# A vision tower on one core: identity products beside the real work, an embedding split in two phases, and an identity matrix loaded by itself

## The chip, the core and the metric

The kernel is one program on one NeuronCore of a Trainium2 chip. The core has five engines that run side by side and meet through semaphores: TensorE (PE: matrix products and transposes, results in the eight PSUM banks), VectorE (DVE), ScalarE (ACT), GpSimd (POOL) and SyncE (SP), which here only issues DMAs. The metric is the device time of one execution in microseconds, lower is better.

## What is computed

Sixteen 96x96 images are cut into 36 patches of 768 numbers, embedded into 192 features, given a class token and positions (37 tokens an image, 592 in all), and sent through four layers. Each layer adds an attention and a feed-forward part to `h`, each on a layer norm of `h`.

```python
h = tok(x, W, class_emb, pos_emb)                     # patches @ W, class token, + positions
h = h + L0_attn(layernorm(h))   # stage A: linear attention, elu(q)+1, elu(k)+1
h = h + L0_ffn(layernorm(h))    # stage B: softmax attention, q/k/v with a top-2 low-rank mixture
h = h + L1_attn(layernorm(h))   # stage C: attention, softmax over the queries, norms on q and k
h = h + L1_ffn(layernorm(h))    # stages D, D2: attention and MLP in a large and a small branch
h = h + L2_attn(layernorm(h))   # stage E: attention with a polynomial for exp
h = h + L2_ffn(layernorm(h))    # stage F: product of int8 values
h = h + L3_attn(layernorm(h))   # stages G, G2: softmax attention and a norm of its own
h = h + L3_ffn(layernorm(h))    # stage H and the tiles after it: 8 experts, top-2, gelu
```

All products run in float32 except the int8 one of stage F (bf16 on chip).

## The kernel before

The 16 images are two halves (called `q` 0 and 1 in the code, eight images or 296 tokens each). Every stage is cut into phases (`T` transposes the normed `xn`, `F` makes queries and keys, `S` scores, `W` values, `X` transposes the exponentials, `O` the weighted sum, `Z` transposes it, `P` projects back; others belong to one stage). `PHASES` lists a half's phases, and the string `ORDER` says at each step which half goes next. `SCHEDULE` is the result, and every engine walks it in this one order: a phase of one half runs on TensorE while ScalarE, VectorE and GpSimd work at the other half's previous phase. Within an engine nothing overtakes. An "AO1" below means stage A, phase O, half 1.

Each product goes into a PSUM bank as a "job". `start_job` waits until the bank's last job was read out (`bank_read`), `end_job` reports the bank filled, and `wait_evacuated` waits until another engine has read named jobs out. After each `P` phase VectorE adds the result to `h` (L963) and takes mean and variance (L869 to L880), GpSimd makes the reciprocal root (L558, L565), and ScalarE writes `xn` (L687, `normalise`). Then `T` transposes `xn` (L1379), and ScalarE (L711) and VectorE (L895) copy the result to `nT`, which `F` reads (L1398).

At sixteen places of the program (`IDLE_T`, `IDLE_R`, `IDLE_O`, `IDLE_CUM`, `IDLE_SLOT`, `IDLE_ROWS`) TensorE multiplies the 128x128 identity with itself into a bank that nobody reads before it is overwritten (`keep_busy`, L1365; `IDLE_ROWS` at L1716). In all the places together these are 202 products. The profile counts two matmul instructions for each float32 product, as for all others.

The start. SP issues the loads of the embedding weights and of the four patch blocks, then waits until VectorE has zeroed some tensors (`zeroed`), and issues small loads, the parameters (L455), and the weights of the stages. ScalarE issues one load of all constants, the identity among them (L675). The phase ("tok", "P") of a half does two things: 24 products of patches and weights into two banks (jobs `tokT`, L1470), which ScalarE copies to `oT` (L740, L741), and six transposes back to rows (jobs `tok`, `blocks_back`, L1387), to which VectorE adds the positions. Before the first of these copies ScalarE waits for `zeroed`, the parameters and the constants.

The end. Stage H picks two experts for each token (phases G and C), rows are stored to DRAM and gathered by expert, and 17 tiles of 128 rows go through the experts' two products (L1442, L1445 and L1455), before the results are scattered, fetched and added.

## Time and profile before

| | us |
|---|---|
| median of three runs | 540.48 |
| the three runs | 540.10, 540.48, 542.89 |
| the profiled execution, its device time | 541.57 |
| its span, first to last instruction | 539.8 |
| TensorE busy with products in it | 469.7 (87%) |
| VectorE, ScalarE, GpSimd busy | 261.8, 174.2, 89.0 |

The profiled execution is 1.09 us over the median and 1.77 us over its own span. Its mean granted TensorE clock is 0.915 of full speed. The clock has two levels in its rows: 1.00 (2.4 GHz) and 0.50 (1.2 GHz). A timeline row gives start, duration, engine, line, operation, output and inputs, and shapes; "x6" are six instructions merged, and the bracket tells how long the engine stood idle before and what ended that.

### The profile page before, as it was taken

What the parts mean: (1) busy time and instruction counts of PE and PEld (TensorE: products, weight loads), DVE (VectorE), ACT (ScalarE), POOL (GpSimd) and SP (SyncE); (2) the same over time, 40 slices, a digit from 0 to 9 for tenths busy, and PEclk for the clock granted to TensorE, in tenths of its full rate; (3) what the DMA queues carried; (4) which work ended last, traced back from release to release, by engine and by line L of the source; (5) the groups of instructions that cost most, each with busy time, mean ns of one, the idle gap of its engine ahead of it and who ended that gap; (6) DMA issues with size and microseconds to landing.
All of it is one profiled execution on the core that took longest, in us unless ns stands there. A gap on an engine that the chain in (4) does not pass through costs nothing.

```text
span 539.8 us, 9339 instructions
## 1 busy us (share of the span) xinstructions
PE 469.7 (87%) x3640; PEld 399.4 (74%) x3640; DVE 261.8 (48%) x718; ACT 174.2 (32%) x427; POOL 89.0 (16%) x154
## 2 busy tenths in 40 slices
PE   3679897998989898999999998899799867999970
PEld 4656685788867687978775878688688766999960
DVE  3147735544638527765362657577656611222212
ACT  0123313421243334444373441554221122233320
POOL 1040010001101110101100002410012376122220
PEclk9789859999989869999999999899967888899995
DMA  8920000000011000000000720044511035894003
GB/s 296 266 59 2 0 1 1 1 1 2 1 43 44 1 1 1 2 2 1 0 1 0 211 54 2 0 134 131 177 35 34 14 102 160 272 284 147 10 0 101
DMA packets 19431, 35.01 MB, mean 65 GB/s; under 512 B 2819, under 2 KB 12963, under 8 KB 19194
## 3 DMA queue, kind: packets, MB, share of 16 engines
q1 hardware_dynamic: 16906, 30.74, 19.3%
q0 software_dynamic: 1632, 2.59, 1.7%
q10 hardware_dynamic: 850, 1.09, 0.6%
q8 instruction: 29, 0.48, 0.4%
q14 instruction: 14, 0.11, 0.1%
HBM read 32.03 MB, written 3.13 MB: 65 GB/s over the span
## 4 chain that ended last, share of the span: by engine, by line
PE 76%; DVE 11%; issue 5%; ACT 3%; DMA 3%; SPq 1%; ACTq 1%; POOL 0%; POOLq 0%; DVEq 0%
PE bank L1418 11%; PE bank L1365 8%; PE bank L1455 7%; PE bank L1624 6%; PE bank L1398 6%; PE bank L1442 4%; PE bank L1711 4%; PE bank L1670 3%; PE bank L1445 3%; PE bank L1685 3%; PE bank L1657 2%; PE bank L1407 2%; PE bank L1640 1%; PE bank L1379 1%; PE bank L1470 1%
## 5 line engine op out<-in xcount | busy, mean ns | idle before, releaser
L558 POOL TENSOR_TENSOR rstd<-rstd_tmp,minus_half 111x3 f32<-111x3 f32 x20 | 17.2, 859 | 323.4 <-DVE rstd_tmp L880 323.4
L1418 PE MATMUL bank<-arena 96*111 96x192 f32 (+1 forms) x320 | 60.1, 340 | 0.0
L1418 PEld LDWEIGHTS bank<-arena 96*111 96x111 f32 (+1 forms) x320 | 55.2, 184 | 2.7 <-issue 2.4
L1365 PE MATMUL bank<-constants 128*128 128x128 f32 x380 | 54.7, 311 | 0.0
L1365 PEld LDWEIGHTS bank<-constants 128*128 128x128 f32 x380 | 53.1, 224 | 1.6 <-issue 1.0
L1398 PE MATMUL bank<-nT,arena 96*96 96x296 f32 (+1 forms) x144 | 41.4, 434 | 3.8 <-DVE nT L895 2.5
L1455 PE MATMUL bank<-arena,et 128*128 128x192 f32 x204 | 40.9, 355 | 3.0 <-ACT et L838 3.0
L1455 PEld LDWEIGHTS bank<-arena,et 128*128 128x128 f32 x204 | 36.0, 205 | 5.7 <-ACT et L838 3.8
L1624 PE MATMUL bank<-arena,qT 96*64 96x222 f32 (+1 forms) x320 | 37.0, 389 | 2.9 <-ACT qT L774 2.1
L917 DVE TENSOR_TENSOR vblk<-bank,constants 111x384 f32<-111x384 f32 x40 | 21.8, 555 | 32.7 <-PE bank L1418 24.3
L1398 PEld LDWEIGHTS bank<-nT,arena 96*96 96x96 f32 (+1 forms) x144 | 23.9, 170 | 16.8 <-issue 6.5
L1624 PEld LDWEIGHTS bank<-arena,qT 96*64 96x64 f32 (+1 forms) x320 | 24.4, 137 | 13.3 <-issue 2.3
L687 ACT ACTIVATE xn<-h,minus_mean_rstd,rstd 111x192 f32<-111x192 f32 (+1 forms) x48 | 22.6, 535 | 33.4 <-POOL minus_mean_rstd L565 33.4
L838 ACT ACTIVATE et<-bank,parameters 128x128 f32<-128x128 f32 x48 | 13.2, 381 | 45.8 <-PE bank L1445 45.8
L1442 PE MATMUL bank<-et,arena 128*128 128x128 f32 x204 | 26.0, 275 | 1.0 <-issue 0.8
L1711 PE MATMUL bank<-arena,oT 96*111 96x192 f32 (+3 forms) x108 | 21.9, 355 | 4.8 <-ACT oT L757 4.0
L908 DVE TENSOR_TENSOR arena<-bank,constants 96x1776 f32<-96x1776 f32 x8 | 16.0, 2002 | 19.5 <-PE bank L1398 12.7
L1442 PEld LDWEIGHTS bank<-et,arena 128*128 128x128 f32 x204 | 24.3, 192 | 1.2 <-issue 1.2
L725 ACT ACTIVATE arena<-bank,constants 96x296 f32<-96x296 f32 x48 | 19.9, 506 | 12.0 <-PE bank L1398 7.8
L1711 PEld LDWEIGHTS bank<-arena,oT 96*111 96x111 f32 (+3 forms) x108 | 18.0, 178 | 7.4 <-ACT oT L757 5.7
L1657 PEld LDWEIGHTS bank<-vblk,et 111*37 111x37 f32 (+1 forms) x640 | 19.5, 125 | 5.4 <-issue 4.3
L780 ACT ACTIVATE arena_e<-arena_e 101x444 f32<-101x444 f32 x24 | 13.7, 573 | 30.0 <-DVE arena_e L925 30.0
(261 smaller groups left out, 790.1 us busy)
## 6 DMA issues: line engine op xcount, KB each, us to landing
arena<-in_w SPq DMA_DIRECT2D x17, 576.0 KB, 4.6
arena<-in_w SPq DMA_DIRECT2D x17, 384.0 KB
arena<-in_w SPq DMA_DIRECT2D x34, 96.0 KB
arena<-in_patches SPq DMA_DIRECT2D x4, 606.0 KB, 8.3
arena<-in_c SPq DMA_DIRECT2D x2, 576.0 KB, 10.9
arena<-in_wpack SPq DMA_DIRECT2D x2, 576.0 KB
arena<-in_wpack SPq DMA_DIRECT2D x1, 1152.0 KB
arena<-in_wpack SPq DMA_DIRECT2D x1, 1008.0 KB
```

Of the source, the lines that this page charges most:

```text
L558: link(g.tensor_tensor(rstd[0:GR, a], rtmp[0:GR, a], mhalf[0:GR, a], ALU.pow))
L687: ins = sc.activation(dst, src, ACT.Identity, scale=rstd[0:m, r:r + 1], bias=nmr[0:m, r:r + 1])
L725: ins = sc.activation(kblk[q][0][:, :, x], src, ACT.Copy, scale=mask[:, x:x + 1])
L917: v.tensor_tensor(vblk[:, 2 * p:2 * p + 2].rearrange("p i g r e -> p (i g) r e")[:, :, :, 0:HD], src, m, ALU.mult).then_inc(*freed(j))
L1365: mm(PS[b][:, 0:128], ident, ident, start=True, stop=True)
L1398: last = mm(o, w(seg, k, col + 96 * s, 96), nt(k, j[1], q)[0:96 + k], start=(k == 0), stop=(k == 1 and not lora))
L1418: last = mm(o, nrep[q][k][0:96 + k, im], w(n + "_qkv", k, 2 * D, D), start=(k == 0), stop=(k == 1 and n != "B"))
L1442: mm(hidden(m), w1b[j % WSETS][:, 128 * m:128 * m + 128], xT[j % 2][:, 0], start=(m < 2), stop=False)
L1455: last = mm(PS[4 + j % 2][:, 0:D], hT[j % 2][:, m], w2b[j % WSETS][:, m], start=(m == 0), stop=(m == MT - 1))
L1624: last = mm(ps[GAP * i:GAP * i + m, HH * TOK * s:HH * TOK * s + HH * TOK], qT[s][:, TOK * im:TOK * im + m], kblk[q][s][:, im % Q8].rearran ...
L1657: last = mm(ps[GAP * pr:GAP * pr + m, VW * i + gw * g:VW * i + gw * (g + 1)], et[q][:, g, TOK * (im - Q8 * q):TOK * (im - Q8 * q) + m], vb ...
L1711: last = mm(ps[0:block_rows(b), D * i:D * i + D], oT[k][0:96 + k, columns(b)], wp, start=(k == 0), stop=(k == 1))
```

## The change

The embedding's phase of a half is split: ("tok", "E") makes the 24 products and their copies, ("tok", "P") the six transposes back. The order at the start becomes E0, P0, E1, AT0, P1 (before: E0 and P0, E1 and P1, AT0). On all engines the loops follow.

The identity (columns 0 to 127 of the constants) is loaded by a DMA of its own ahead of the rest, and TensorE waits for that one at P0, and for the rest before AF0. ScalarE waits for the parameters and the constants only ahead of stage A's first `normalise`, no longer ahead of its first copy.

Identity products are added at 16 places, 74 in all. Before stage A's queries of half 0 (3), AO1 (4), the expansion "dx" of stage B (5 and 3), BF1 (5), CS0 (8), CP0 (8), FP0 (5), GZ1 (4), GP1 (10), both gate phases of stage H (3 each), both expert-bias products "eb" (3 each), 3 more at the start of the expert tiles (15 for 12), and 4 behind the first tile's transposes. In the gate phases of stage H the wait for `nT` now stands ahead of the bias product (L1524), which ran before it until now.

```diff
-IDLE_CUM, IDLE_SLOT, IDLE_ROWS = 9, 6, 12
-PHASES = ([("tok", "P")]
+IDLE_CUM, IDLE_SLOT, IDLE_ROWS = 9, 6, 15
+IDLE_DX, IDLE_AD, IDLE_S, IDLE_P, IDLE_Q, IDLE_Z, IDLE_BACK = (5, 3), 5, 8, 8, 5, 4, 10
+PHASES = ([("tok", "E"), ("tok", "P")]
...
-            act.dma_start(cst[:], consts).then_inc(loaded["consts"], 16)
+            act.dma_start(ident, consts[:, 0:128]).then_inc(loaded["ident"], 16)
+            act.dma_start(cst[:, 128:], consts[:, 128:]).then_inc(loaded["consts"], 16)
...
             act.wait_ge(zeroed, ZEROED)
-            act.wait_ge(loaded["params"], 16)
-            act.wait_ge(loaded["consts"], 16)
...
+                if (n, ph) == ("A", "T") and q == 0:
+                    act.wait_ge(loaded["params"], 16)
+                    act.wait_ge(loaded["consts"], 16)
+                if (n, ph) == ("tok", "E"):
...
+                if (n, ph) == ("tok", "P"):
                     if q == 0:
-                        pe.wait_ge(loaded["consts"], 16)
+                        pe.wait_ge(loaded["ident"], 16)
                     wait_evacuated(*[("tokT", c) for c in cs])
...
                 if (n, ph) == ("A", "F"):
+                    if q == 0:
+                        keep_busy(("q", n, q, 0), 3)
+                        pe.wait_ge(loaded["consts"], 16)
...
                 if (n, ph) == ("A", "O"):
+                    if q == 1:
+                        keep_busy(("o", n, cs[0]), 4)
...
                 if (n, ph) == ("H", "G"):
+                    keep_busy(("gate", n, q), 3)
                     ps = start_job(("gate", n, q))
                     hg = prm("h_gate").rearrange("p (k e) -> p k e", k=3)
+                    wait_evacuated(("nT", n, q, 0), ("nT", n, q, 1))
                     mm(ps[0:GR, 0:OB * NE], ones[:, 0:GR], ...)
-                    wait_evacuated(("nT", n, q, 0), ("nT", n, q, 1))
...
+                    keep_busy(("dx", q), IDLE_DX[q])
                     wait_evacuated(("dT", q))
...
+                    if (n, q) == ("C", 0):
+                        keep_busy(("p", n, cs[0]), IDLE_P)
                     wait_evacuated(*[("oT", n, q, s) for s in range(2)])
...
             turn_x(0)
+            for _ in range(4):
+                mm(PS[7][:, 0:128], ident, ident, start=True, stop=True)
```

TensorE at the start of the program, before (x24 are the embedding products, "constants,oT" the transposes back, "constants,xn" stage A's transposes):

```order
L1470 MATMUL bank<-arena 96x148 x24
L1387 MATMUL bank<-constants,oT 111x96 x4
L1387 MATMUL bank<-constants,oT 74x96 x2
L1470 MATMUL bank<-arena 96x148 x24
L1387 MATMUL bank<-constants,oT 111x96 x4
L1387 MATMUL bank<-constants,oT 74x96 x2
L1379 MATMUL bank<-constants,xn 96x111 x2
L1379 MATMUL bank<-constants,xn 96x74
L1379 MATMUL bank<-constants,xn 96x111 x2
L1379 MATMUL bank<-constants,xn 96x74
```

And now:

```order
L1473 MATMUL bank<-arena 96x148 x24
L1390 MATMUL bank<-constants,oT 111x96 x4
L1390 MATMUL bank<-constants,oT 74x96 x2
L1473 MATMUL bank<-arena 96x148 x24
L1382 MATMUL bank<-constants,xn 96x111 x2
L1382 MATMUL bank<-constants,xn 96x74
L1382 MATMUL bank<-constants,xn 96x111 x2
L1382 MATMUL bank<-constants,xn 96x74
L1390 MATMUL bank<-constants,oT 111x96 x4
L1390 MATMUL bank<-constants,oT 74x96 x2
L1368 MATMUL bank<-constants 128x128 x3
L1401 MATMUL bank<-nT,arena 96x296 x4
```

The second half's embedding products now stand right behind the first half's transposes back, its own transposes back behind stage A's, and three identity products follow.

ScalarE at the start, before:

```order
L675 DMA constants<-in_consts 128x1248
L740 ACT_TABLE_LOAD [waits loaded_consts,bank0_filled,loaded_params]
L740 ACTIVATE oT<-bank 96x148 [waits zeroed]
L741 ACTIVATE oT<-bank 96x148
L740 ACTIVATE oT<-bank 96x148 [waits bank1_filled]
L741 ACTIVATE oT<-bank 96x148
L740 ACTIVATE oT<-bank 96x148 [waits bank4_filled]
```

And now:

```order
L676 DMA constants<-in_consts 128x128
L677 DMA constants<-in_consts 128x1120
L743 ACT_TABLE_LOAD [waits bank0_filled]
L743 ACTIVATE oT<-bank 96x148 [waits zeroed]
L744 ACTIVATE oT<-bank 96x148
L743 ACTIVATE oT<-bank 96x148 [waits bank1_filled]
L744 ACTIVATE oT<-bank 96x148
```

The table load and the first copy wait no longer for parameters and constants; that wait stands at the first L689 (L687 before).

TensorE between stage A's products of keys and values ("arena_e,x_y") and its phase O of half 1 ("arena,qT"), before:

```order
L1499 MATMUL bank<-arena_e,x_y 96x102 x16
L1513 MATMUL bank<-arena,qT 64x102 x2
L1513 MATMUL bank<-arena,qT 37x102 x2
L1513 MATMUL bank<-arena,qT 64x102 x2
L1513 MATMUL bank<-arena,qT 37x102 x2
```

And now:

```order
L1506 MATMUL bank<-arena_e,x_y 96x102 x16
L1368 MATMUL bank<-constants 128x128 x4
L1522 MATMUL bank<-arena,qT 64x102 x2
L1522 MATMUL bank<-arena,qT 37x102 x2
L1522 MATMUL bank<-arena,qT 64x102 x2
L1522 MATMUL bank<-arena,qT 37x102 x2
```

Four identity products stand where TensorE reached a wait for the masked products.

TensorE at CZ0 (the row "constants,x_y" x8) and CP0 ("arena,oT"), before:

```order
L1371 MATMUL bank<-constants,x_y 96x101 x8
L1711 MATMUL bank<-arena,oT 111x192 x4
L1711 MATMUL bank<-arena,oT 74x192 x2
L1624 MATMUL bank<-arena,qT 64x222 x2
L1624 MATMUL bank<-arena,qT 37x222 x2
```

And now:

```order
L1374 MATMUL bank<-constants,x_y 96x101 x8
L1368 MATMUL bank<-constants 128x128 x8
L1734 MATMUL bank<-arena,oT 111x192 x4
L1734 MATMUL bank<-arena,oT 74x192 x2
L1642 MATMUL bank<-arena,qT 64x222 x2
L1642 MATMUL bank<-arena,qT 37x222 x2
```

Eight identity products stand between the transposes and the projection that waits for their copies.

## Rows read from the trace of the kernel before

**Rows 1.** The page: granted clock in 40 slices, and the chain's shares by engine.

```profile
PEclk9789859999989869999999999899967888899995
...
PE 76%; DVE 11%; issue 5%; ACT 3%; DMA 3%; SPq 1%; ACTq 1%; POOL 0%; POOLq 0%; DVEq 0%
```

**Rows 2.** Timeline, TensorE, 8 to 64 us: start, duration, operation [idle before <-releaser].

```profile
20.81 1.35 PE L1387 MATMUL bank<-constants,oT 96*111 96x96 f32 x6 [4.88 <-ACT oT L741]
21.96 7.68 PE L1470 MATMUL bank<-arena 128*96 128x148 f32 x48
...
31.50 0.72 PE L1379 MATMUL bank<-constants,xn 111*96 111x111 f32 x6 [0.45 <-ACT xn L687]
34.02 3.17 PE L1398 MATMUL bank<-nT,arena 96*96 96x296 f32 x8 [1.80 <-DVE nT L895]
...
49.30 2.18 PE L1398 MATMUL bank<-nT,arena 96*96 96x296 f32 x8
...
61.70 2.43 PE L1513 MATMUL bank<-arena,qT 96*64 96x102 f32 x32 [0.91 <-DVE arena L1152]
```

**Rows 3.** The same view, all engines, 0 to 45 us: ScalarE and VectorE.

```profile
18.54 1.28 ACT L740 ACT_TABLE_LOAD   x1 [18.54 <-DMA parameters<-in_params]
...
33.30 0.46 DVE L895 COPY nT<-bank 96x296 f32<-96x296 f32 x1
```

**Rows 4.** Patch loads by line: issue min/median/max ns, first and last start; landing.

```profile
L448 SPq DMA_DIRECT2D arena<-in_patches x4: 416/518/652, 1.3 to 2.9; - x4
...
DMA to landing us min/median/max: 6.7/8.3/9.6
```

**Rows 5.** Stretches, embedding products alone: length, busy (instructions), granted clock, DMA share, GB/s.

```profile
21.90:24.80 2.90, 2.84 (x12) 0.50 1.01 246
```

**Rows 6.** The same view, identity products alone.

```profile
76.50:79.40 2.90, 2.90 (x15) 0.50 0.00 0
142.60:146.80 4.20, 4.20 (x38) 1.00 0.00 0
```

**Rows 7.** Timeline, all engines, 58 to 84 us.

```profile
67.50 4.15 PE L1711 MATMUL bank<-arena,oT 96*111 96x192 f32 x12 [0.60 <-issue]
70.41 0.56 DVE L963 TENSOR_TENSOR h<-bank,h 111x384 f32<-111x384 f32 x1 [3.01 <-PE bank L1711]
...
74.84 1.41 ACT L687 ACTIVATE xn<-h,minus_mean_rstd,rstd 111x192 f32<-111x192 f32 x3
...
76.21 4.19 PE L1365 MATMUL bank<-constants 128*128 128x128 f32 x22
```

**Rows 8.** Timeline, all engines, 144 to 206 us.

```profile
150.82 4.91 PE L1624 MATMUL bank<-arena,qT 96*64 96x222 f32 x32 [2.15 <-ACT qT L774]
...
157.71 5.39 PE L1418 MATMUL bank<-arena 96*111 96x192 f32 x32
...
183.54 2.51 PE L1711 MATMUL bank<-arena,oT 96*111 96x192 f32 x12 [2.25 <-ACT oT L757]
...
185.99 6.20 PE L1624 MATMUL bank<-arena,qT 96*64 96x222 f32 x32
...
192.12 8.82 PE L1418 MATMUL bank<-arena 96*111 96x192 f32 x32
```

**Rows 9.** Timeline, TensorE, 180 to 222 us.

```profile
217.17 3.25 PE L1624 MATMUL bank<-arena,qT 96*64 96x222 f32 x32
```

**Rows 10.** Timeline, all engines, 329 to 357 us.

```profile
333.22 0.66 PE L1695 MATMUL bank<-w_bf,n_quant 96*111 96x192 bf16 x6
```

**Rows 11.** Timeline, all engines, 384 to 432 us.

```profile
391.96 1.35 PE L1387 MATMUL bank<-constants,oT 96*111 96x96 f32 x6 [2.86 <-issue]
...
392.80 1.42 ACT L687 ACTIVATE xn<-h,minus_mean_rstd,rstd 111x192 f32<-111x192 f32 x3 [3.60 <-POOL minus_mean_rstd L565]
...
397.20 0.68 PE L1379 MATMUL bank<-constants,xn 111*128 111x111 f32 x6
```

**Rows 12.** Stretches, identity products alone, columns as in rows 5.

```profile
399.70:423.40 23.70, 14.62 (x72) 0.73 0.08 21
```

More of the change, by code:

```diff
@@ L112 @@
           + [("H", p) for p in ("T", "G", "C")])
-ORDER = ("01000010101101101010110010000101010101010010100110110111001010011011010101011001001010100110110110101001010100110110010111")
+ORDER = ("0010100010101101101010110010000101010101010010100110110111001010011011010101011001001010100110110110101001010100110110010111")
 SCHEDULE, _at = [], [0, 0]
@@ L132, in phase_jobs @@
     if n == "tok":
-        return [("tokT", c) for c in cs] + [("tok", c) for c in cs]
+        return [("tokT" if ph == "E" else "tok", c) for c in cs]
     if ph == "T":
@@ L355, in freed @@
             return bank_read[where[j][0]], 1
-        loaded = {n: sem(f"loaded_{n}") for n in ["consts", "params", "tokw", "bup", "fc2w", "w8", "b2e"]
+        loaded = {n: sem(f"loaded_{n}") for n in ["ident", "consts", "params", "tokw", "bup", "fc2w", "w8", "b2e"]
                   + [f"patch{c}" for c in range(PAIRS // 2)] + ["positions"] + [a for a, _ in LOADS]}
@@ L735, in _ @@
                 kind = KIND.get(n)
-                if n == "tok":
+                if (n, ph) == ("A", "T") and q == 0:
+                    act.wait_ge(loaded["params"], 16)
+                    act.wait_ge(loaded["consts"], 16)
+                if (n, ph) == ("tok", "E"):
                     for c in range(2 * q, 2 * q + 2):
@@ L1111, in _ @@
                 cs, ps = range(2 * q, 2 * q + 2), range(P8 * q, P8 * q + P8)
-                if n == "tok":
+                if (n, ph) == ("tok", "P"):
                     for c in cs:
@@ L1461, in _ @@
                 cs, ps8 = range(2 * q, 2 * q + 2), range(P8 * q, P8 * q + P8)
-                if n == "tok":
+                if (n, ph) == ("tok", "E"):
                     for c in cs:
@@ L1471, in _ @@
                         end_job(("tokT", c), last)
+                if (n, ph) == ("tok", "P"):
                     if q == 0:
-                        pe.wait_ge(loaded["consts"], 16)
+                        pe.wait_ge(loaded["ident"], 16)
                     wait_evacuated(*[("tokT", c) for c in cs])
@@ L1517, in _ @@
                 if ph == "Z":
+                    if (n, q) == ("G", 1):
+                        keep_busy(("oT", n, q, 0), IDLE_Z)
                     wait_evacuated(*[("o", n, c) for c in cs])
@@ L1547, in _ @@
                     end_job(("eT", q), last)
+                    keep_busy(("eb", cs[0]), 3)
                     if q == 0:
@@ L1608, in _ @@
                 if ph == "F" and n != "A":
+                    if (n, q) == ("B", 1):
+                        keep_busy(("k", n, q, 0), IDLE_AD)
                     wait_evacuated(("nT", n, q, 0), ("nT", n, q, 1))
@@ L1615, in _ @@
                 if ph == "S":
+                    if (n, q) == ("C", 0):
+                        keep_busy(("s", n, 0), IDLE_S)
                     wait_evacuated(*[(a, n, q, s) for s in range(2) for a in "kq"])
@@ L1688, in _ @@
                     if q == 0:
+                        keep_busy(("int", cs[0]), IDLE_Q)
                         pe.wait_ge(wconv, 1)
@@ L1697, in _ @@
                 elif (n, ph) in (("D2", "P"), ("G", "P")):
+                    if (n, q) == ("G", 1):
+                        keep_busy(("back", n, cs[0]), IDLE_BACK)
                     wait_evacuated(*[("f2" if n == "D2" else "oT",) + ((q, s) if n == "D2" else (n, q, s)) for s in range(2)])
@@ L1702, in _ @@
                 elif ph == "P" and n in KIND:
+                    if (n, q) == ("C", 0):
+                        keep_busy(("p", n, cs[0]), IDLE_P)
                     wait_evacuated(*[("oT", n, q, s) for s in range(2)])
```

## The prediction, made before the changed kernel ran

> **What bounds the kernel now.** I read the page's chain first: 76% of it is TensorE, so the time is mostly TensorE's own row of work, and what counts is how fast that row runs and where it has holes [rows 1]. The page's clock line says next that it doesn't always run at full speed: the slices at 54 to 81 us, 175 to 202 us and 391 to 432 us lie lowest inside the work. Third, the timeline shows what stands ahead of each fall. TensorE had been idle 4.88 us at the start, 0.91 us before 61.70 (right behind narrow products), 2.15 us before 150.82, 2.25 us before 183.54 and 2.86 us before 391.96, and each time what follows runs slow [rows 2, 8, 11]. Two runs of the same work show what half clock costs: 32 score instructions take 6.20 us against 3.25, 32 value instructions 8.82 against 5.39 [rows 8, 9]. So a hole costs twice: itself, which the chain may need anyway, and the slow stretch behind it.
>
> **An identity product.** 38 instructions (19 products) fill 4.20 us at clock 1.00, so one product is 0.22 us; 15 instructions (7.5 products) fill 2.90 us at clock 0.50, 0.39 us [rows 6]. With the ends of a group I take 0.235 and 0.41. The 74 added ones are 17.4 us at full clock and 30.3 us at half. They cost nothing as long as a group is shorter than the hole it stands in.
>
> **The start, E0 to AT0.** E0 ends at 15.93 (20.81 less the idle 4.88). ScalarE was held by the parameters until 18.54, then came the table load of 1.28 us and four copies [rows 2, 3]. Now the table load waits for E0's first bank only and hides behind its second, and the last two copies need about 0.6 us (from 19.82 to 20.81 four copies and the hand-over took 1.0). P0 then starts at 16.5 and E1 at 17.2 instead of 21.96. The patches are no hindrance: issues start at 1.3 to 2.9 us and land at most 9.6 us later, by 12.5 [rows 4]. That is 4.8 us. E1 ran its first 12 instructions at half clock in 2.84 us, and the other 36 in the remaining 4.84 [rows 2, 5]; with only 0.6 us of hole ahead it should keep full clock, 1.3 us less. AT0 then comes 6.1 us sooner than 31.50. Parameters and constants are there by then, since the parameters arrived at 18.54. I take **-6.1** (bounds -4.8 and -6.6). The small load of the identity costs nothing if it lands by 16.5; the whole constants must have landed by 18.54 even now.
>
> **AF0.** P1 moves behind AT0, so VectorE copies `nT` (at 33.30 now, 1.1 us after AT0's end) without P1's tokens ahead of it [rows 3]. AF0 then waits for P1 (0.8) and the three products (0.7) instead of the 1.80 us idle: -0.3. At full clock its first 8 instructions need 2.18 instead of 3.17 us: -1.0 [rows 2]. Against this, P1 no longer fills the way from E1 to AT0: a hole of about 1.9 us (now 0.65 and 0.45 around P1) that nothing fills, as long as the ones that the clock fell behind. If it falls, AT0, P1 and the three products lose 1.5 us. I take **-0.6** (bounds +0.5 and -1.8).
>
> **AO1 to BT1.** Four products are 0.94 us in a hole of 0.91: no cost, and TensorE is dense where it fell [rows 2]. From 61.70 on nearly everything ran at half clock, up to 79.5. AP1 begins at 67.50 and VectorE starts on its first bank at 70.41; from there ScalarE has `xn` ready at 76.25, 5.84 us on engines that this clock doesn't touch [rows 7]. At full clock the first bank takes 1.45 instead of 2.91, and the 5.8 us from 61.70 to 67.50, half products and half hand-overs, shrink by about 1.4. `xn` is ready at 73.4. The eleven products that stood there already end at 80.4 now, 4 us behind `xn`; at full clock they need 2.6 and end with it. BT1 moves from 80.24 to 73.5: **-6.8** if the clock holds, 0 if not. Stage B's other 13 products (1.18, 0.70, 1.18 us) go into waits for copies; I take 0, bound 2.7 at half clock with the holes half filled.
>
> **CS0 and CP0.** Eight products (1.88 us) into 2.15 and 2.25. Behind the first, the scores need 3.25 instead of 4.91: **-1.7**. Behind the second, 6.20 becomes 3.25 and 8.82 becomes 5.39: **-6.4** [rows 8, 9]. Who is late next? DT0 needs a norm of about 6 to 8 us behind CP0's first bank, ready near 192.5; TensorE gets there at 194.4 at best. So it isn't.
>
> **FP0.** Here no hole stands in the timeline: L1695 at 333.22 carries no idle time [rows 10]. Five products push FP0 and EP1 back, and both feed norms that later phases wait for: **+1.2** (bounds 0 and +2.1).
>
> **GZ1, GP1 and stage H.** Ten products are 2.35 us in 2.86; GP1 starts at 391.96 either way. At full clock it and the next ten products end at 395.1, and `xn` is ready at 394.2, so HT0 comes at 395.1 instead of 397.20: **-2.1** [rows 11]. In stage H 72 instructions of 36 products took 14.62 us at a mean clock of 0.73; at full clock 8.5 [rows 12]. VectorE's selection chain covers most of the difference. The added twelve products and the bias product behind its wait cost up to 1.5. Together **-1.0** (bounds +1.5 and -4). At the tiles 3 and 4 products: **+0.3** (0 to +0.7).
>
> **A rule against it.** Transposes in the stretch at 391.96 took 1.35 us at half clock, so transposes do follow the clock [rows 11]. The Trainium skill ("TensorE: Matmul & The Clock Gate", Part 4: PE-mode transpose) says that the full clock doesn't engage for transposes, since they don't count as activity the same way. By that rule AO1's four products would be followed by too little, and the -6.8 be lost (first rival). The same page (Part 1) has the watch free-running against the program, by which the places of the falls differ between runs.
>
> **Sum.** -6.1 -0.6 -6.8 -1.7 -6.4 +1.2 -2.1 -1.0 +0.3 = -23.2. A run that is shifted this far will have a fall or two at other holes, such as the one at AT0; one short stretch cost 1.7 above, and I add that once: -21.5. The profiled execution took 541.57, so 520.1; it stands 1.09 over the median, so **519** on the scale of the 540.48.
>
> **Rivals.**
> 1. *The clock falls at AO1 or soon behind it all the same*, as narrow products and transposes follow. For it: before 61.70 the idle was only 0.91, so the work around it counts too. Against it: the same kinds at 43 to 49 us kept full clock. 519 + 6.8 = 526 (524 to 531). Chance 0.27.
> 2. *All falls are gone*, no new one comes, and stage H pays more: 519 - 1.7 - 1.2 - 3 - 1.5 (FP0 hidden) = 511.6 (508 to 514). Chance 0.13.
> 3. *The products hold nothing and only the start gains*: CS0 and CP0 fall as before, 541.57 - 6.1 - 1.1 + 2.7 = 537 (531 to 537.7). Chance 0.10.
> 4. *Slower: the products are reached at half clock*, after holes ahead of them, and overrun. 30.3 us of products stand in holes that take at most 16 (8.2 of it at AO1, CS0, CP0 and GP1, the rest my estimate for the small ones), so 14 us land on TensorE's row, less 6.1 at the start: 548. It decides once more than 6 of the 14 us are real while nothing else is won. Against it: most groups stand where the profile has 1.00. Chance 0.02.
> 5. *Nothing measurable*: 3 and 4 cancel. Chance 0.03.
>
> The forecast's own case (514 to 525) has 0.45. The range 510 to 531 takes in it, the first rival and most of the second. About 0.5% (2.7 us) is what a measurement of this kernel can tell from no change: faster 0.94, same 0.04, slower 0.02.
>
> **What would show it.** E1 starting near 17.2 and AT0 near 25.4; no idle time over 0.3 at AO1, CS0 and CP0; granted clock 1.00 from AO1 to BT1 and from CP0 to DT0; L1695 a good microsecond behind EZ1; HT0 within 3.2 us of GP1's start. Wrong would be a half-clock stretch over 10 us anywhere, or `nT`, `xn` or `kblk` late where TensorE now waits.

## The result, and the profile after

| | before | changed |
|---|---|---|
| median, us | 540.29 (10 runs, 538.09 to 546.16) | 521.02 (10 runs, 516.00 to 524.97) |
| ratio, 95% interval | | 0.9621 (0.9576 to 0.9666) |
| profiled execution, device time | 541.57 | 518.60 |
| its span | 539.8 | 516.9 |
| its mean granted clock | 0.915 | 0.961 |

The change takes 19.3 us off the median, and 23.0 off the profiled execution. The forecast was 519 on the scale of the median and 520.1 on that of the profile. The time of one and the same kernel follows its granted clock: of the changed kernel's executions the 516.0 one had a mean clock of 0.963, the 524.97 one 0.951, and one of 526.79, which stands outside the ten of the table, 0.948. This spread matters below. The intervals of the ratios leave out executions over 1.5% above the fastest of the same kernel, which for kernels that spread widely cuts into the very falls in question, so medians and lists below are of all executions.

The page of the changed kernel's profile (for [rows 1]):

```profile
span 516.9 us, 9637 instructions
...
PE 465.9 (90%) x3788; PEld 400.0 (77%) x3788; DVE 261.3 (51%) x718; ACT 174.3 (34%) x427; POOL 89.0 (17%) x154
...
PEclk9999989989999999999999999899988987999995
...
PE 80%; DVE 10%; issue 4%; ACT 3%; DMA 2%; ACTq 1%; POOL 0%; SPq 0%; POOLq 0%; DVEq 0%
```

The deep slices around 60 to 80 us and 180 to 200 us are gone from the clock line, and most of what low clock is left stands in stage H and the tiles. TensorE is busy for 3.8 us less than before, though it runs 148 instructions more. The other 19.1 of the 22.9 us are idle time that has gone: at the start, and in holes that now hold products.

Its timeline, TensorE, the start (for [rows 2, 3]; L1473 is the embedding, L1390 the transposes back, L1382 the phases T, L1368 identity products, L1401 the queries):

```profile
16.71 0.76 PE L1390 MATMUL bank<-constants,oT 96*111 96x96 f32 x6 [0.65 <-ACT oT L744]
17.31 6.24 PE L1473 MATMUL bank<-arena 128*96 128x148 f32 x48
25.42 0.72 PE L1382 MATMUL bank<-constants,xn 111*96 111x111 f32 x6 [1.87 <-ACT xn L689]
...
26.55 0.86 PE L1368 MATMUL bank<-constants 128*128 128x128 f32 x6
27.25 2.18 PE L1401 MATMUL bank<-nT,arena 96*96 96x296 f32 x8
```

The idle 4.88 us ahead of P0 are 0.65, E1 takes 6.24 us and not 7.68, and AT0 starts 6.08 us sooner. The new hole ahead of AT0, 1.87 us, is there as forecast, and in this execution the clock stayed up behind it.

The same view around AO1 (L1522) and AP1 (L1734), up to BT1 (L1382 at 64.77), for [rows 2, 7]:

```profile
52.24 1.16 PE L1368 MATMUL bank<-constants 128*128 128x128 f32 x8
53.33 1.66 PE L1522 MATMUL bank<-arena,qT 96*64 96x102 f32 x32
...
57.75 2.18 PE L1734 MATMUL bank<-arena,oT 96*111 96x192 f32 x12 [0.60 <-ACT oT L760]
...
62.32 2.62 PE L1368 MATMUL bank<-constants 128*128 128x128 f32 x22
64.77 0.68 PE L1382 MATMUL bank<-constants,xn 111*96 111x111 f32 x6
```

Every row has its full-clock length: 1.66 for 2.43, 2.18 for 4.15, 2.62 for 4.19. BT1 comes 15.47 us sooner. 8.50 of that were there at AM0, and the rest, 6.97, was won from AO1 on.

The same view at CS0 (L1642 at 138.72), CP0 (L1734 at 169.74) and behind it, for [rows 8]:

```profile
136.41 1.97 PE L1368 MATMUL bank<-constants 128*128 128x128 f32 x16
138.72 3.22 PE L1642 MATMUL bank<-arena,qT 96*64 96x222 f32 x32 [0.33 <-ACT qT L777]
...
167.34 1.97 PE L1368 MATMUL bank<-constants 128*128 128x128 f32 x16
169.74 2.21 PE L1734 MATMUL bank<-arena,oT 96*111 96x192 f32 x12 [0.43 <-ACT oT L760]
171.88 3.25 PE L1642 MATMUL bank<-arena,qT 96*64 96x222 f32 x32
175.06 5.48 PE L1421 MATMUL bank<-arena 96*111 96x192 f32 x32
180.38 0.68 PE L1382 MATMUL bank<-constants,x_y 111*96 111x111 f32 x6
```

The holes of 2.15 and 2.25 us are 0.33 and 0.43 (the prediction's sign was none over 0.3), and the scores and values behind CP0 take 3.25 and 5.48 instead of 6.20 and 8.82.

A place where a short fall is new, one where the change pays, and one where it is repaid: BP0 (110.72), FP0 (L1714, for [rows 10]), GP1 and HT0 (for [rows 11]).

```profile
110.72 3.85 PE L1734 MATMUL bank<-arena,oT 96*111 96x192 f32 x12 [0.60 <-ACT oT L760]
...
312.13 0.87 PE L1374 MATMUL bank<-constants,x_y 101*96 101x101 f32 x8 [1.18 <-DVE x_y L1168]
312.84 1.30 PE L1368 MATMUL bank<-constants 128*128 128x128 f32 x10
313.98 0.66 PE L1714 MATMUL bank<-w_bf,n_quant 96*111 96x192 bf16 x6
...
372.69 0.77 PE L1390 MATMUL bank<-constants,oT 96*111 96x96 f32 x6 [0.60 <-issue]
...
375.56 0.68 PE L1382 MATMUL bank<-constants,xn 111*128 111x111 f32 x6
```

The five products of FP0 stand in the open and cost 1.14 us. HT0 follows GP1 after 2.87 us, where it was 5.24. The twelve instructions at 110.72 took 3.85 us, where the same twelve took 2.18 at 57.75: a fall in stage B that the profile of before didn't have at this place.

Stretches of the changed kernel: length, busy time by engine, granted clock, DMA share, GB/s. The fourth is stage H's work up to the tiles (for [rows 12]).

```profile
52.20:64.80 12.60, 11.35 (x109) 10.10 (x108) 9.55 (x31) 4.85 (x10) 2.65 (x5) 1.00 0.01 1
...
64.80:138.70 73.90, 71.49 (x566) 59.38 (x564) 38.41 (x85) 22.52 (x52) 4.25 (x6) 0.95 0.01 1
...
169.70:180.40 10.70, 10.66 (x77) 9.35 (x78) 4.01 (x13) 4.73 (x10) 2.55 (x6) 1.00 0.00 0
...
375.60:404.50 28.90, 27.91 (x214) 25.91 (x211) 19.78 (x74) 6.11 (x13) 5.70 (x10) 0.88 0.13 33
```

Set against the forecast, term by term (starts of the same rows in the two profiles):

| term | forecast | measured |
|---|---|---|
| start, up to AT0 | -6.1 | -6.08 |
| AT0 to AM0 (the term AF0) | -0.6 | -2.42 |
| AO1 to BT1 | -6.8 | -6.97 |
| CS0 | -1.7 | -1.69 |
| CP0 to DT0 | -6.4 | -6.59 |
| FP0 | +1.2 | +1.14 |
| GP1 to HT0 | -2.1 | -2.38 |
| stage H | -1.0 | -1.66 |
| tiles | +0.3 | +0.34 |
| new falls | +1.7 | +3.35 (1.68 at 70 us, 1.67 at 111 us) |
| sum | -21.5 | -22.97 (the spans differ by 22.96) |

### The profile page after: what moved, and what is told of

Read it like the earlier page. It is cut to its first block, busy times and chain, and to the rows that moved or that the text cites. A ratio compares the mean times of both kernels' runs of the same rounds, so it can differ in the third digit from the quotient of the medians.

```text
span 516.9 us, 9637 instructions
## 1 busy us (share of the span) xinstructions
PE 465.9 (90%) x3788; PEld 400.0 (77%) x3788; DVE 261.3 (51%) x718; ACT 174.3 (34%) x427; POOL 89.0 (17%) x154
## 3 DMA queue, kind: packets, MB, share of 16 engines
q10 hardware_dynamic: 994, 1.09, 0.6%
## 4 chain that ended last, share of the span: by engine, by line
PE 80%; DVE 10%; issue 4%; ACT 3%; DMA 2%; ACTq 1%; POOL 0%; SPq 0%; POOLq 0%; DVEq 0%
PE bank L1421 10%; PE bank L1368 9%; PE bank L1458 8%; PE bank L1401 7%; PE bank L1642 6%; PE bank L1445 5%; PE bank L1734 4%; PE bank L1688 4%; PE bank L1448 3%; PE bank L1703 3%; PE bank L1473 3%; PE bank L1675 3%; PE bank L1410 2%; PE bank L1658 2%; PE bank L1382 1%
## 5 line engine op out<-in xcount | busy, mean ns | idle before, releaser
L1368 PE MATMUL bank<-constants 128*128 128x128 f32 x514 | 66.2, 285 | 0.0
L1368 PEld LDWEIGHTS bank<-constants 128*128 128x128 f32 x514 | 62.7, 199 | 2.0 <-issue 1.1
L1421 PE MATMUL bank<-arena 96*111 96x192 f32 (+1 forms) x320 | 56.8, 327 | 0.0
L1421 PEld LDWEIGHTS bank<-arena 96*111 96x111 f32 (+1 forms) x320 | 52.2, 175 | 2.3 <-issue 2.1
L1401 PE MATMUL bank<-nT,arena 96*96 96x296 f32 (+1 forms) x144 | 41.4, 434 | 0.8 <-DVE nT L898 0.8
L689 ACT ACTIVATE xn<-h,minus_mean_rstd,rstd 111x192 f32<-111x192 f32 (+1 forms) x48 | 22.6, 536 | 39.1 <-POOL minus_mean_rstd L566 39.1
L1401 PEld LDWEIGHTS bank<-nT,arena 96*96 96x96 f32 (+1 forms) x144 | 24.2, 172 | 13.5 <-issue 3.2
L1642 PE MATMUL bank<-arena,qT 96*64 96x222 f32 (+1 forms) x320 | 32.4, 354 | 1.0 <-DVE arena L911 0.7
L1642 PEld LDWEIGHTS bank<-arena,qT 96*64 96x64 f32 (+1 forms) x320 | 22.3, 125 | 9.0 <-issue 2.6
L783 ACT ACTIVATE arena_e<-arena_e 101x444 f32<-101x444 f32 x24 | 13.7, 573 | 29.9 <-DVE arena_e L928 29.9
L1734 PE MATMUL bank<-arena,oT 96*111 96x192 f32 (+3 forms) x108 | 21.2, 349 | 2.8 <-ACT oT L760 2.8
L841 ACT ACTIVATE et<-bank,expert_b 128x128 f32<-128x128 f32 x54 | 14.9, 375 | 25.1 <-PE bank L1448 25.1
```

The lines of the kernel that those rows point to most:

```text
L689: ins = sc.activation(dst, src, ACT.Identity, scale=rstd[0:m, r:r + 1], bias=nmr[0:m, r:r + 1])
L841: sc.activation(hT[b][:, m], PS[2 * b + m % 2][:, TILE * (m // 2):TILE * (m // 2) + TILE], ACT.Gelu, bias=bias[:, m:m + 1]).then_inc(gelu_ ...
L1368: mm(PS[b][:, 0:128], ident, ident, start=True, stop=True)
L1401: last = mm(o, w(seg, k, col + 96 * s, 96), nt(k, j[1], q)[0:96 + k], start=(k == 0), stop=(k == 1 and not lora))
L1421: last = mm(o, nrep[q][k][0:96 + k, im], w(n + "_qkv", k, 2 * D, D), start=(k == 0), stop=(k == 1 and n != "B"))
L1642: last = mm(ps[GAP * i:GAP * i + m, HH * TOK * s:HH * TOK * s + HH * TOK], qT[s][:, TOK * im:TOK * im + m], kblk[q][s][:, im % Q8].rearran ...
```

## The experiments

The profile fits the forecast closely. But a fit of two single executions doesn't show that each term has the cause that I gave it. The theory to be tested: a hole of 1 to 3 us makes the clock fall behind it, and the products stop that, each at its own place. The rivals: the falls are a matter of where a hole lies in an execution, so that products at one place may be worth little; or the start alone moves the program off its bad places.

**The start alone** (all 74 products taken out of the changed kernel), and **the products alone** (the old embedding phase, load and waits).

```diff
# start_only: every added keep_busy(...) and the four products after turn_x(0) gone
-IDLE_CUM, IDLE_SLOT, IDLE_ROWS = 9, 6, 15
+IDLE_CUM, IDLE_SLOT, IDLE_ROWS = 9, 6, 12
# products_only
-PHASES = ([("tok", "E"), ("tok", "P")]
+PHASES = ([("tok", "P")]
...
-            act.dma_start(ident, consts[:, 0:128]).then_inc(loaded["ident"], 16)
-            act.dma_start(cst[:, 128:], consts[:, 128:]).then_inc(loaded["consts"], 16)
+            act.dma_start(cst[:], consts).then_inc(loaded["consts"], 16)
...
+            act.wait_ge(loaded["params"], 16)
+            act.wait_ge(loaded["consts"], 16)
```

> The changed start (two phases of the embedding, identity loaded by itself, ScalarE's wait moved) with none of the 74 added identity products and the gate's bias product where it was. Theory (the products hold the clock at their places): the start's 6 to 8 us are gained and nothing else, the clock falls at AO1, CS0, CP0 and GP1 as before; 532 to 535 us. Rival (the falls only moved away because the program is shifted in time): most falls are gone without any product; 519 to 524 us.

> All 74 added identity products, with the start as before. Theory: 23 less the start's 6 to 8 us are gained, 524 to 528 us, and the clock stays at 1.00 behind AO1, CS0 and CP0. Rival (the shift did it): about 540 us, with falls at the old places.

Measured beside 543.67 us for the kernel before (13 runs): the start alone 536.95 (531.02 to 543.80, 10 runs), ratio 0.9878 (0.9827 to 0.9929). The products alone 526.24 (525.85 to 527.50, 4 runs), ratio 0.9686 (0.9629 to 0.9744). So the products carry most of it (3.1% of the time), and the start two fifths of that (1.2%). The start alone isn't one time but several: 531.0 and 531.3, then 535.1 to 538.1, then four of 543.7 to 543.8, with mean clocks of 0.926, 0.911 to 0.918, and 0.902 or 0.903. The start's gain stands in the one that was profiled (AT0 at 24.68 us). The slower ones have the lower clocks; where they lost the time isn't shown, as none of them was profiled. The kernel with the products but the old start stays within 1.7 us. The profile of the start alone (device time 531.02) has these TensorE rows at CS0 and CP0:

```profile
140.45 6.17 PE L1630 MATMUL bank<-arena,qT 96*64 96x222 f32 x32 [2.15 <-ACT qT L777]
146.55 4.12 PE L1717 MATMUL bank<-arena,oT 96*111 96x192 f32 x12
...
176.33 2.83 PE L1717 MATMUL bank<-arena,oT 96*111 96x192 f32 x12 [2.25 <-ACT oT L760]
179.09 5.93 PE L1630 MATMUL bank<-arena,qT 96*64 96x222 f32 x32
```

Behind the same 2.15 us at CS0 the clock now stayed low for both the scores and the projection (6.17 and 4.12), where [rows 8] have 4.91 and full clock after it. The place is the same, the length of the fall isn't. And at AO1, where I expected a fall as before, the profile has an idle 0.90 us, no products, and no fall.

**One group taken out of the changed kernel**: AO1's four, or CP0's eight.

```diff
# no_ao1
                 if (n, ph) == ("A", "O"):
-                    if q == 1:
-                        keep_busy(("o", n, cs[0]), 4)
# no_cp0
-                    if (n, q) == ("C", 0):
-                        keep_busy(("p", n, cs[0]), IDLE_P)
```

> The changed kernel without the four products ahead of AO1. Theory: a hole of 0.9 us comes back behind narrow products, the clock falls there, and BT1 comes some 7 us later; 526 to 529 us. Rival: the hole was too short to matter, the fall before was chance; 520 to 522 us with clock 1.00 from AO1 to BT1.

> The changed kernel without the eight products ahead of CP0. Theory: the hole of 2.2 us comes back, and the scores and values behind it run at half clock for 6 us or more; 525 to 528 us. Rival: no fall or one short one; 520 to 523 us.

Without AO1's: 519.76 (517.20, 519.32, 520.19, 530.01), ratio 0.9563 (0.9491 to 0.9634). Without CP0's: 520.27 (519.28, 519.29, 521.26, 533.99), ratio 0.9572 (0.9498 to 0.9646). Neither is slower than the changed kernel's 0.9614 to 0.9621, where my theory wanted 526 or so for each. The rows in question, the first from the kernel without AO1's products, the others from the one without CP0's:

```profile
55.58 1.75 PE L1520 MATMUL bank<-arena,qT 96*64 96x102 f32 x32 [0.90 <-DVE arena L1155]
```

```profile
169.79 2.21 PE L1732 MATMUL bank<-arena,oT 96*111 96x192 f32 x12 [2.25 <-ACT oT L760]
171.93 3.25 PE L1642 MATMUL bank<-arena,qT 96*64 96x222 f32 x32
```

The holes of 0.90 and 2.25 us are back to the hundredth, and the work behind them runs at full clock (1.75 and 3.25; 2.43, partly at half clock, and 6.20 in [rows 2, 8]). So a hole doesn't make the clock fall each time. It can: the one execution of four at 530.01 had a mean clock of 0.939, and that at 533.99 one of 0.936, against 0.954 to 0.963 in the others. That these two fell at the hole in question fits their size but isn't shown, since neither was profiled.

**The changed kernel again, and three groups taken out together** (AO1's, CS0's and CP0's, 20 of the 74 products).

```diff
# no_three: no_ao1 and no_cp0, and
-                    if (n, q) == ("C", 0):
-                        keep_busy(("s", n, 0), IDLE_S)
```

> The changed kernel once more, beside its variants on one chip. Both theories: 0.96 of the kernel before. The runs without AO1's and without CP0's products showed no fall there in their profile, though one run in four of each took 10 us and more over the others. Theory as it now stands: a hole doesn't make the clock fall each time but in a part of the executions, and the products take that part away; the changed kernel's runs lie within about 9 us of each other and none 10 us over the median. Rival: such outliers come in it as well.

> The changed kernel without the products at AO1, CS0 and CP0. Theory (each hole is a chance of a fall): a third to a half of the runs lie 6 to 14 us over the lowest ones, the median 2 to 6 us over the changed kernel's. Rival (these three groups do nothing, the shift of the start and the other groups did it): runs and median as the changed kernel's within 1.5 us.

Beside 542.07 for the kernel before (11 runs): the changed kernel 520.50 (519.80 to 524.05, 6 runs), ratio 0.9614 (0.9567 to 0.9660). Without the three groups 525.47, ratio 0.9581 (0.9511 to 0.9651, without the three slowest). All its times, with each one's mean clock:

```
us     518.64  520.55  523.63  527.32  529.18  539.90
clock  0.960   0.955   0.951   0.944   0.943   0.921
```

With the three holes open the kernel can still run in 518.6, and it can take 539.9. Three of the six lie above all eighteen executions of the changed kernel (516.0 to 526.8), three among them. That speaks against the rival, by which the three groups do nothing, though six executions give the size only roughly, and the two ratios' intervals overlap. In the profile of the kernel without the three groups CS0's hole was followed by half clock, CP0's wasn't:

```profile
136.08 4.89 PE L1638 MATMUL bank<-arena,qT 96*64 96x222 f32 x32 [2.15 <-ACT qT L777]
...
168.77 2.21 PE L1728 MATMUL bank<-arena,oT 96*111 96x192 f32 x12 [2.25 <-ACT oT L760]
```

The profiles of all kernels of this study, thirteen with both of the changed kernel, show it place by place. In how many did half clock begin in the hole or within 4 us behind it, where it was open and where products filled it?

| place | idle time of the hole, us | open: half clock behind it | filled: half clock behind it |
|---|---|---|---|
| AT0 (changed start) | 1.87 | 3 of 7 | 0 of 3 |
| AO1 | 0.90 | 2 of 5 | 0 of 8 |
| BP0 | 1.05 and 0.60 | 4 of 10 | 0 of 3 |
| CS0 | 2.15 | 4 of 4 | 0 of 9 |
| CP0 | 2.25 | 2 of 5 | 0 of 8 |
| FP1 | 1.42 | 9 of 10 | 0 of 3 |

So an open hole is a chance of a fall, 24 in 41, and behind a filled one there was none in 34. How large the chance is depends on the place and not only on the hole's length: CS0's was followed by half clock every time, CP0's longer one in two of five. Why, isn't shown. These six are the places where a fall was seen; others stayed at full clock in the profile of before. At AO1, CS0 and CP0 half clock followed 7 of 9 open holes in the three kernels without any added product and 1 of 5 in those with the other groups in place, too few to say more. The times tell the same: their spread goes from 21.3 us to 4.3 with the three groups in (six of each; the changed kernel's twelve earlier executions spread over 10.8). The median goes from 525.5 to 520.5, about 5 us, not the 14.9 that the forecast's terms add up to (6.8 + 1.7 + 6.4), since the profile of before happened to have all three falls.

One program shows the chance by itself. The changed kernel's second profile, TensorE, at the hole ahead of AT0:

```profile
25.95 0.72 PE L1382 MATMUL bank<-constants,xn 111*96 111x111 f32 x6 [1.87 <-ACT xn L689]
...
27.28 1.54 PE L1368 MATMUL bank<-constants 128*128 128x128 f32 x6
```

Against the first profile everything here comes 0.53 us later, with the same 1.87 us hole, and the six identity instructions take 1.54 us instead of 0.86: half clock. The first profile had it at full. The Trainium skill ("TensorE: Matmul & The Clock Gate", Part 1) says that the chip's watch on TensorE runs free of the program and that the same kernel therefore meets it differently in each run. The two profiles agree with that: 0.86 against 1.54 us for the same row.

**FP0 and more holes.** The five products of FP0 taken out; and on top of that the holes left in the profile filled: 7 ahead of AT0, 4 each in BZ0, DZ0 and EZ1, 2 in BP0, 5 more in CO0, 6 in FP1.

```diff
# no_fp0
-                        keep_busy(("int", cs[0]), IDLE_Q)
# more_holes, as well
-IDLE_T = {("B", 1): 11, ...
+IDLE_T = {("A", 0): 7, ("B", 1): 11, ...
-IDLE_O = {("B", 0): 12, ("C", 0): 12, ...
+IDLE_O = {("B", 0): 12, ("C", 0): 17, ...
+IDLE_ZS, IDLE_PS = (("B", 0), ("D", 0), ("E", 1), ("G", 1)), {("B", 0): 2, ("C", 0): 8}
...
+                    else:
+                        keep_busy(("int", cs[0]), 6)
```

> The changed kernel without the five products ahead of FP0. Theory: no hole stands there, so the products push everything behind them back by 1.1 us; by the timeline L1695's phase comes that much sooner after EZ1, and the median is 1 us lower, which the runs' spread may hide. Rival: they keep the clock up for what follows, and without them a fall of 1.7 us or more is added.

> The changed kernel with FP0's five products gone and products in the holes over 1 us that its own profile still shows: 7 ahead of AT0 (hole 1.87), 4 ahead of BZ0 (1.05), 2 ahead of BP0 (0.60), 5 more ahead of CO0 (1.19), 4 ahead of DZ0 (1.05) and EZ1 (1.18), 6 ahead of FP1 (1.42). Theory: FP0 gives 1.1 us, the short falls at 111 and 326 us go (1.7 us each), 4 to 5 us below the changed kernel, and the runs lie closer together. Rival: the added products overrun their holes, and the falls come elsewhere: within 1.5 us of the changed kernel.

Beside the same 542.07: without FP0's 518.60 (515.81 to 522.04, 6 runs), ratio 0.9567 (0.9517 to 0.9616). With more holes filled 515.29 (513.94 to 518.30, 6 runs), ratio 0.9505 (0.9459 to 0.9551), whose interval lies wholly below the changed kernel's but overlaps with the one without FP0's five. FP0 (L1713) in the kernel without its five:

```profile
312.79 0.87 PE L1374 MATMUL bank<-constants,x_y 101*96 101x101 f32 x8 [1.18 <-DVE x_y L1168]
313.50 0.66 PE L1713 MATMUL bank<-w_bf,n_quant 96*111 96x192 bf16 x6
```

It starts 0.71 us behind EZ1's start and not 1.85, so the five cost 1.14 us there. The whole kernel's gain of 1.9 us is no surer than its intervals, which overlap. With the holes filled, the one ahead of AT0 looks like this:

```profile
23.21 1.72 PE L1369 MATMUL bank<-constants 128*128 128x128 f32 x14
25.24 0.72 PE L1383 MATMUL bank<-constants,xn 111*96 111x111 f32 x6 [0.31 <-ACT xn L690]
```

Idle 0.31 us instead of 1.87, and 25.24 instead of 25.42: free, as a filled hole should be. The falls at 111 and 326 us are gone from its profile, as I expected. But the profile without FP0's five has neither of them, with both holes open, so one profile doesn't credit them to the products; the table above does it better. The mean clock of its six runs is 0.961 to 0.970, that of the changed kernel's six 0.954 to 0.960. That the runs would lie closer together didn't come true (4.4 us against 4.3).

**What of the start does it.** The kernel before with one edit: ScalarE's wait for parameters and constants moved to stage A's first norm. The embedding isn't split and the identity isn't loaded by itself.

```diff
             act.wait_ge(zeroed, ZEROED)
-            act.wait_ge(loaded["params"], 16)
-            act.wait_ge(loaded["consts"], 16)
...
+                if (n, ph) == ("A", "T") and q == 0:
+                    act.wait_ge(loaded["params"], 16)
+                    act.wait_ge(loaded["consts"], 16)
```

> The kernel before with one edit: ScalarE waits for the parameters and constants ahead of stage A's first norm, no longer ahead of its first copy. The embedding stays one phase, one load of constants, no added products. Theory (that wait is the start's gain, the split of the phase adds only the order of P1 and AT0): P0 at 16.5 to 17.3 us, AT0 near 25.5, AF0 near 28, a median 5 to 7 us below the kernel before. Rival (the split or the identity's own load is needed for it): less than 3 us.

Its timeline, TensorE:

```profile
17.14 0.77 PE L1388 MATMUL bank<-constants,oT 96*111 96x96 f32 x6 [0.65 <-ACT oT L742]
17.74 6.24 PE L1471 MATMUL bank<-arena 128*96 128x148 f32 x48
...
25.85 0.72 PE L1380 MATMUL bank<-constants,xn 111*96 111x111 f32 x6 [0.45 <-ACT xn L687]
28.36 1.94 PE L1399 MATMUL bank<-nT,arena 96*96 96x296 f32 x6 [1.79 <-DVE nT L896]
```

P0, E1 and AT0 stand within 0.43 us of the changed kernel's. The wait alone gives 5.65 of the 6.08 us; waiting at TensorE's P0 for the whole constants costs next to nothing: P0 follows ScalarE's copies after the same 0.65 us. What the split adds is seen at AF0, which follows AT0 after 2.51 us here and after 1.83 us in the changed kernel. The time was 537.94 (530.52 to 546.06, 10 runs) beside 540.53 (17 runs), ratio 0.9971 (0.9885 to 1.0058): 2.6 us in the median, where I expected 5 to 7. With a mean clock of 0.900 to 0.928 from run to run the gain can't be told from nothing, though it stands in the timeline: the kernel around it still has all its other holes.

**Less in stage H, and products where no hole is.** Both start from the kernel with more holes filled. The first takes out the twelve products in the gate phases and "eb", and puts the bias product ahead of its wait again. The second adds four products ahead of the second half's "gate" in stage B, where TensorE has no idle time.

```diff
# more_no_h
-                    keep_busy(("gate", n, q), 3)
...
-                    keep_busy(("eb", cs[0]), 3)
# carry_bg1
+                    if q == 1:
+                        keep_busy(("gate", q), 4)
```

> The version with more holes filled, without the twelve products of stage H's gate and expert-bias phases and with the gate's bias product ahead of its wait again. Theory (the holes there are 0.3 to 0.5 us, the groups 0.7, and VectorE's chain sets the pace): the gate phases come 0.2 to 0.3 us sooner each and the median falls by 0 to 1 us. Rival (they hold the clock through stage H): more half-clock stretches in stage H and the median 1 to 3 us higher.

> The version with more holes filled, and four products ahead of BG1's gate where no hole stands: the clock fell at 68 to 74 us in each profile of the changed start so far, behind narrow products, and that cost 1.4 to 1.9 us. Theory: the fall goes and the products cost 0.9, so 0.5 to 1 us are gained by the timeline. Rival: the fall stays, and 0.9 us are lost.

Without stage H's twelve: 512.31 (510.92 to 514.82, 6 runs), ratio 0.9491 (0.9439 to 0.9542). With the four more: 515.11 (510.90 to 518.64, 6 runs), ratio 0.9513 (0.9445 to 0.9581). Stage H to the tiles, first with the twelve, then without, the same stretch of both (the granted clock is the third number from the end):

```profile
371.00:404.50 33.50, 31.48 (x245) 29.43 (x243) 22.11 (x88) 6.12 (x13) 8.21 (x13) 0.90 0.12 31
```

```profile
371.00:404.50 33.50, 30.89 (x215) 28.86 (x215) 22.12 (x89) 6.11 (x13) 7.81 (x12) 0.80 0.12 31
```

The clock is 0.80 instead of 0.90, and yet the tiles' first products start at 401.76 instead of 401.06, only 0.7 us later. The chain that ended last says why: with the twelve it runs through VectorE's selection work from 374.1 to 384.9 us, without them it stays on TensorE, whose identity products at half clock (3.90 us for eighteen instructions, 4.57 for twenty-four) end little later than VectorE's work did: its copy to `nT` in the second half starts at 385.60 us instead of 384.46. So in these two profiles holding the clock in stage H buys next to nothing. That the twelve do harm isn't shown (0.9491 and 0.9505 have overlapping intervals). The version without them is the fastest of this study, about 7 us below the changed kernel if both are taken by their ratios to the kernel before. The four products in stage B go against a fall of another kind. In the changed kernel's first profile it looks like this:

```profile
67.03 0.76 PE L1608 MATMUL bank<-et,constants 8*128 8x296 f32 x2 [0.16 <-DVE et L1188]
...
68.91 1.29 PE L1594 MATMUL bank<-nT,arena 96*128 96x296 f32 x4
70.00 2.18 PE L1401 MATMUL bank<-nT,arena 96*96 96x296 f32 x4
```

The last row takes 1.16 us at full clock. No hole stands ahead of this fall: TensorE was idle for 0.16 us. Nine profiles have stage B's added products but not these four, and all nine have half clock here, from some point between 68.5 and 77.9 us on, with at most 0.16 us idle in the 8 us ahead of it. What runs there are narrow products (96x8 and 1x24). With the four more, in the one profile of that kernel, it is gone:

```profile
67.28 1.16 PE L1369 MATMUL bank<-constants 128*128 128x128 f32 x8
68.37 0.37 PE L1589 MATMUL bank<-constants,ones 1*111 1x24 f32 x2
```

They put the gate's products 1.2 us back against the rows ahead of them, the missing fall gives 1.6 us, and the run times show no difference. Whether they pay is open. But a fall needs no hole, and a long row of narrow products is an untested suspect.

## Why the prediction was right, and where it wasn't

**The time.** 519 against 521.02, inside the range of 510 to 531, and faster, as given with 0.94. Part of the closeness is luck of scale: I took 1.09 off, because the profiled execution of before stood that far over its median. The changed kernel's profile stood 2.42 under its own. An offset between a profile and the runs is a draw too, and carries nothing over to another kernel.

**The start** was right in its steps: P0 at 16.71 (16.5 forecast), E1 at 17.31 (17.2), 6.24 us at full clock. The run with the wait alone shows the cause of nearly all of it. The bound of -4.8 to -6.6 held.

**AF0** was mis-sized: -0.6 forecast, -2.42 measured, outside the bound of -1.8. Three parts make up the 1.8 us. I charged 0.7 for a possible fall behind the new hole at AT0, which this execution didn't have and the next one did. And I counted the half clock only for the first eight query instructions, while it reached on into the keys and values: AF0 to AM0 was 9.01 us and is 7.28, 1.73 less where I had 1.0. And AF0 follows AT0 0.69 us sooner, not 0.3.

**AO1, CS0, CP0.** The sizes were right to 0.2 us each, as differences between those two profiles. What failed is the step under them, the reading that the hole is followed by the slow stretch: that what stands ahead of each fall causes it every time, so that a filled hole yields the whole of what the slow stretch took. The rows of before spoke against it already: holes of 1.36, 1.28, 1.19 and 1.18 us (ahead of 82.54, 94.64, 172.96 and 332.52) had full clock behind them and are longer than the 0.91 at AO1:

```profile
82.54 0.73 PE L1594 MATMUL bank<-et,constants 8*128 8x296 f32 x2 [1.36 <-issue]
```

The runs put in its place: an open hole makes a fall possible, in a part of the executions (24 of 41 cases in the profiles), and products in it keep the fall away (34 of 34). The second half of the theory, that the products hold the clock at their places, is shown; the first half, a fall each time, holds at CS0 alone (4 of 4). CP0's 2.25 us hole was followed by full clock in the profile without its products, and three of those four runs were as fast as the changed kernel. The three groups are worth about 5 us in the median. The first rival's condition, a fall at AO1 all the same, was not met in any profile of the changed kernel, nor in the one without the four products. The Trainium skill's statement that the full clock doesn't engage for transposes ("TensorE: Matmul & The Clock Gate", Part 4) isn't borne out here: in the profile of before six transposes of one kind (L1379) take 0.68 us at granted clock 1.00 (at 80.24) and 1.22 at 0.50 (at 64.06), and those right behind AO1 ran at full clock in the changed kernel. Whether transposes alone would bring the full clock or hold it, no run shows.

**If the falls are chance, why did the sum hold?** Because the profile of before has about as much half clock as its runs have on average (clock 0.915 in the profile, 0.906 to 0.921 in the eleven runs with the median 542.07). It is likely that the sum over all falls is steadier than the single terms; only one execution of this kernel was profiled. That this one had all three falls, and a typical mean clock, is luck for the sum. The 54 other products must then be worth more than their terms: without the three groups the kernel still stands 16.6 us under the one before, the start gives 6.7, so by these medians some 10 us are theirs, where the forecast's terms for them (AF0, FP0, HT0, stage H, tiles) come to 2.2 and the two profiles to 5.0. Which of them it is, I haven't shown. Stage B's 13, which I took at 0, are the first to ask: the profile with the start alone is low from 78.8 to 85.6 us, and that of the changed kernel isn't.

**FP0** was right in place and price. Its five products are the one group that is plainly in the way in the timeline; in the run times that isn't clear of the spread.

**The allowance for new falls** was one, 1.7 us, and it was two, 3.35. In the second profile of the same kernel one was at another place (27 us) and one at the same (71 us, one row earlier). **Stage H** was -1.66 against -1.0, inside its bounds, and mostly not by the twelve products: the kernel without them loses 0.7 us there.

**Rivals.** The second, all falls gone, gave 511.6. The changed kernel didn't get there, but the version with more holes filled and stage H's products out did, at 512.31, and not by that rival's way: its profile still has the fall at 70 us and a clock of 0.80 in stage H. The third, the products hold nothing, gave 537. That price for the start alone was good (536.95), its condition is refuted by the products alone. The fourth, products reached at half clock overrun their holes, showed only in small: in the changed kernel's second profile AF0 follows AT0 after 2.67 us instead of 1.83, with the three products at half clock.

## What to carry to other kernels

When TensorE sets the pace, fill its holes of 1 to 3 us with identity products whose length (0.235 us each at full clock) stays just under the hole; this steadies the time as well as it shortens it. Don't price a single fall of the clock by one profile: list the mean clock of every run, and credit a filled hole with a share of what the slow stretch took. Look for falls behind long rows of narrow products too. In a place with no idle time products cost their length (1.14 us for five), and what they hold there has to be worth more.

## What was not expected of the hardware

The same hole of 2.25 us, with the same work before and behind it, was followed by full clock in one kernel's profile and by up to 13.7 us of half clock in another's (185.3 to 199.0 us before). Between two profiles of one program, 0.53 us apart in their starts, a 1.87 us hole did and didn't bring the clock down. At CS0, though, the same hole of 2.15 us was followed by half clock in all four profiles that have it. And the kernel with the start alone has its ten times in clusters, four of them within 0.12 us (543.68 to 543.80) and two more within 0.3 (531.02 and 531.32), as if the falls took one of a few patterns. Profiles of kernels that differ in a few products only agree with that: falls begin at 70, 111 and 326 us in the changed kernel's first profile and in that without CP0's products, and at 27, 71 and 327 us in its second and in that without AO1's.
